# x laid out twice, the first LayerNorm folded into centred weights and a row factor, phase 1 and transition reordered

**Profile.** How to read it: one execution, slowest core, us unless ns; L and a number is a source line. 1 busy time by engine, 2 the same in 40 slices (tenths; PEclk the granted TensorE clock), 3 DMA queues, 4 the chain that set the end, 5 groups by cost and what they waited for, 6 DMA issues and landing times.

```text
span 1081.5 us, 16401 instructions
## 1 busy us (share of the span) xinstructions
PE 1002.7 (93%) x5425; PEld 627.0 (58%) x5425; DVE 807.0 (75%) x1631; ACT 491.0 (45%) x981; POOL 294.2 (27%) x354
## 2 busy tenths in 40 slices
PE   9888864999989999999999999999999999999996
PEld 8767643567656565655656564645555555556543
DVE  6888999897776959688596969586777878685332
ACT  5555734455454453454444344434343444443331
POOL 1333433231411223141232323242332313210100
PEclk9999966999999999999999999999999999999998
DMA  6011110100202002020100100101010101011000
GB/s 209 34 39 39 59 39 20 40 1 1 79 1 78 0 0 78 0 78 0 57 2 2 59 28 30 59 0 58 0 58 0 58 0 58 0 39 38 1 20 20
DMA packets 14129, 37.36 MB, mean 35 GB/s; under 512 B 3217, under 2 KB 5521, under 8 KB 14097
## 3 DMA queue, kind: packets, MB, share of 16 engines
q1 hardware_dynamic: 14096, 36.97, 10.3%
HBM read 28.58 MB, written 8.39 MB: 34 GB/s over the span
## 4 chain that ended last, share of the span: by engine, by line
PE 48%; DVE 33%; issue 12%; ACT 5%; DVEq 1%; ACTq 0%; DMA 0%; POOL 0%; POOLq 0%
PE ffp L347 23%; PE yp L347 12%; PE wp L347 11%; DVE att L1043 4%; DVE att L1038 4%; DVE v_lo L931 3%; DVE h_lo L931 3%; DVE att L1050 3%; DVE ln_stats L936 2%; DVE kv L985 2%; DVE qsc L1029 2%; PE acc L347 1%; ACT v_hi L710 1%; DVE ln_a_stats L936 1%; DVE k_lo L931 1%
## 5 line engine op out<-in xcount | busy, mean ns | idle before, releaser
L347 PE MATMUL ffp<-h_hi,w 128*128 128x512 f16 x1024 | 390.0, 381 | 10.1 <-DVE h_lo L931 9.9
L347 PE MATMUL ffp<-h_lo,w 128*128 128x512 f16 x1024 | 389.0, 380 | 0.0
L931 DVE SCALAR_TENSOR_TENSOR h_lo<-ffp,h_hi 128x512 f16<-128x512 f32 x192 | 131.0, 686 | 171.0 <-ACT h_hi L733 170.2
L733 ACT ACTIVATE h_hi<-ffp 128x512 f16<-128x512 f32 x192 | 113.8, 593 | 220.2 <-PE ffp L347 220.2
L347 PEld LDWEIGHTS ffp<-h_hi,w 128*128 128x128 f16 x1024 | 100.3, 98 | 139.4 <-DVE h_lo L931 16.0
L347 PEld LDWEIGHTS ffp<-h_lo,w 128*128 128x128 f16 x1024 | 100.6, 98 | 112.1 <-issue 1.1
L1368 POOL TENSOR_TENSOR qsc_lo<-qsc,qsc_hi 128x512 fp32r<-128x512 f32 x64 | 83.5, 1335 | 190.0 <-ACT qsc_hi L718 189.9
L1380 POOL TENSOR_TENSOR fo<-fo,x 128x1024 f32<-128x1024 f32 x16 | 38.0, 2374 | 300.4 <-ACT fo L745 300.4
L347 PE MATMUL yp<-w,h_hi 128*128 128x256 f16 x512 | 113.7, 273 | 5.6 <-DVE h_lo L931 5.6
L347 PE MATMUL yp<-w,h_lo 128*128 128x256 f16 x512 | 113.5, 273 | 0.0
L1043 DVE RECIPROCAL att<-att 128x512 f32<-128x512 f32 x32 | 107.3, 3352 | 1.0
(11 more groups left out here) (154 smaller groups left out, 1955.8 us busy)
## 6 DMA issues: line engine op xcount, KB each, us to landing
xa<-x SPq DMA_DIRECT2D x16, 512.0 KB, 3.4
pos_rows<-pos_rows_in SPq DMA_DIRECT2D x16, 512.0 KB, 4.8
x1n<-x SPq DMA_DIRECT2D x16, 512.0 KB, 5.4
out<-fo SPq DMA_DIRECT2D x16, 512.0 KB, 2.9
h_hi<-k SPq DMA_DIRECT2D x2, 512.0 KB, 6.9
qsc<-wkv_t SPq DMA_DIRECT2D x1, 512.0 KB, 5.7
h_lo<-k SPq DMA_DIRECT2D x1, 512.0 KB, 5.3
qsc<-wq_t SPq DMA_DIRECT2D x1, 256.0 KB, 5.2
```

Source lines behind the costliest of these rows:

```text
L347: return nc.tensor.matmul(dst, lhs, rhs, start=start, stop=stop)
L733: nc.scalar.activation(dst, hidden_bank(n)[:], ACT.Relu).then_inc(s_hh, 1)
L931: return nc.vector.scalar_tensor_tensor(out=dst, in0=src, scalar=scalar, in1=hi, op0=sign_op, op1=ALU.subtract)
```

**Old kernel.**

| | us |
|---|---|
| time, median of 3 runs (1081.15 to 1084.3) | 1082.59 |
| profiled execution, its span | 1081.5 |
| TensorE busy in it (93%) | 1002.7 |
| VectorE busy (75%) | 807.0 |
| ScalarE busy (45%) | 491.0 |
| GpSimd busy (27%) | 294.2 |

**Task.**

```python
x = x + ln(attn(ln(x)))
x = x + ln(ffn(ln(x)))

# attn: q = relu(x Wq^T + bq), k = relu(x Wk^T + bk), v = x Wv^T + bv, split into heads
idx = pi / 2 * arange(1, L + 1) / L
q_ = concat([q * sin(idx), q * cos(idx)]); k_ = concat([k * sin(idx), k * cos(idx)])
kv = einsum('nld,nlm->ndm', k_, v)
z = 1 / maximum(einsum('nld,nd->nl', q_, k_.sum(axis=1)), 1e-4)
out = (q_ @ kv) * z @ Wo^T + bo

# ffn: h = [x, -x]; h = 2 relu(s0 * h @ w0); h = 2 relu(s1 * h @ w1); h = s2 * h @ w2
# ln(x) = (x - mean) / sqrt(var + 1e-5)
```

**Patch.** The host passes x a second time as `xt`, feature-major in chunks. The LayerNorm of x is not computed ahead of the projections. The mean is taken out of the weights, W - mean(W over the input features), with a matmul by a matrix that holds 1/256 and a subtraction; the factor 1/sqrt(var + eps) is applied after the projection: in the bias pass of k, in the position factors of v (`pos_r`), and for q by a row that travels through memory (`r_dram`). The bias of v goes into the head matrices. TensorE has no transposes of x any more; the low part of x is made by GpSimd. q is kept raw, multiplied by the row factor on GpSimd, and gets bias and relu on ScalarE before the position factors. The weights w1 are converted by ScalarE instead of GpSimd. The loops over the chunks of phase 1 are written out, two of four sums of a chunk move into the next chunk, and the transition has a new order on all engines.

```diff
+        "xt": np.ascontiguousarray(a(L0_attn_x).reshape(NCH, P, T, E).transpose(0, 3, 2, 1)).reshape(NCH, E, CH),
...
+            def load_r(c):
+                src = r_dram[bass.ds(c, 1), :].to_broadcast([P, CH])
...
-            def transpose_x(a, banks=wp):
-                pe.wait_ge(s_xn, a * T + T)
-                for h in range(KE):
-                    for t in range(T):
-                        last = nc.tensor.transpose(banks[h][:, t * P:(t + 1) * P], xn[:, t, h * P:(h + 1) * P], ident[:])
-                    last.then_inc(s_xtp, 1)
...
+            def weight_means():
+
+                pe.wait_ge(s_wkvf, 16)
+                for k in range(KE):
+                    last = mm(wp[0][:], mean_l[:], wkv_f[:, k, :], k == 0, k == KE - 1)
+                last.then_inc(s_mean, 1)
...
-            with pe.Fori(0, NB) as a:
+            def project(a):
+
                 pe.wait_ge(s_xtl, a * KE + KE)
                 project_kv(a, 0, wide)
+                if not isinstance(a, int) or a > 0:
+                    sum_kv(a - 1, 2)
                 project_kv(a, 1, wide)
-                pe.wait_ge(s_wlo, 2)
-                project_q(a)
+                if not isinstance(a, int) or a > 0:
+                    sum_kv(a - 1, 3)
+                after(pe, s_q, a * KE)
+                pe.wait_ge(s_wlo, 2 * KE)
+                project_q(a, 0)
                 project_kv(a, 2, wide)
                 sum_kv(a, 0)
+                project_q(a, 1)
                 project_kv(a, 3, wide)
                 sum_kv(a, 1)
-                pe.wait_ge(s_q, a * KE + KE)
-                transpose_x(a + 1)
-                sum_kv(a, 2)
-                sum_kv(a, 3)
...
-            def norm_x(a):
-                after(act, s_xtp, a * KE)
-                norm(ln_a, a, xn, xa, s_xn)
...
+            def finish_q(c, pos):
+
                 for h in range(KE):
...
+                    act.wait_ge(s_qn, c * KE + h + 1)
+                    here = q_all[:, h, bass.ds(pos * CH, CH)]
+                    nc.scalar.activation(here, here, ACT.Relu, bias=bq_col[:, h:h + 1]).then_inc(s_qr, 1)
...
-                nc.vector.tensor_tensor(kv[:, b, :], banks[t % len(banks)][:], bkv_row[:], ALU.add).then_inc(s_kv, 1)
...
+                nc.vector.scalar_tensor_tensor(
+                    out=kf[:, b, :], in0=banks[t % len(banks)][:, 0:E], scalar=ln_a.rstd[:, buf(a), t:t + 1],
+                    in1=bkv_row[:, 0:E], op0=ALU.mult, op1=ALU.add).then_inc(s_kf, 1)
...
+            def scale_q(c, pos):
+
+                pool.wait_ge(s_rr, c * 16 + 16)
+                pool.wait_ge(s_q, c * KE + KE)
+                for h in range(KE):
+                    here = q_all[:, h, bass.ds(pos * CH, CH)].rearrange("p (t j) -> p t j", t=T)
+                    nc.gpsimd.tensor_tensor(here, here, r_row[:].rearrange("p (j t) -> p t j", t=T), ALU.mult
+                                            ).then_inc(s_qn, 1)
+
+            def split_x(a):
+
+                b = buf(a)
+                for h in range(KE):
+                    pool.wait_ge(s_xth, a * KE + h + 1)
+                    nc.gpsimd.tensor_tensor(xt_lo[b][:, h, :], xt_raw[:, h, :], xt_hi[b][:, h, :].bitcast(F32),
+                                            ALU.subtract).then_inc(s_xtl, 1)
```

More of the change, by code:

```diff
@@ L142, in build @@
         h2_hi = sb("h2_hi", [P, KF, CH], F16)
+        with (nc.sbuf_tensor("xt0_hi", [P, KE, CH], F32R) as xt0_hi,
+              nc.sbuf_tensor("xt0_lo", [P, KE, CH], F32R) as xt0_lo):
+            pass
         h2_lo = sb("h2_lo", [P, KF, CH], F16)
+        xt_hi = (xt0_hi, sb("xt1_hi", [P, KE, CH], F32R))
+        xt_lo = (xt0_lo, sb("xt1_lo", [P, KE, CH], F32R))
         fo = sb("fo", [P, T, E])
@@ L254, in build, with buf @@
         s_out = sem("out_ready")
+        def buf(a):
+            return a % 2 if isinstance(a, int) and a < NB + 2 else 1
         x_c = x.rearrange("(c p t) e -> c p (t e)", p=P, t=T)
@@ L314, in _ @@
             sp.dma_start(k2_u8[:, half:KF].bitcast(U32), k2[half * P:F].rearrange("(k p) f -> p k f", p=P)).then_inc(s_late, 16)
+            load_xt(2)
             load_x(2)
+            store_r(1, 1)
             load_rows(0)
+            load_r(0)
             load_xr(0)
-            with sp.Fori(3, NB + 1) as a:
+            for a in range(3, NB):
+                load_xt(a)
                 load_x(a)
+                store_r(a - 1, buf(a - 1))
+            load_xt(NB)
+            load_x(NB)
+            store_r(NB - 1, buf(NB - 1))
+            load_r(1)
             load_rows(1)
+            load_xt(NB + 1)
             load_x(NB + 1)
+            store_r(NB, buf(NB))
+            load_xt(NB + 2)
             load_x(NB + 2)
+            load_r(2)
             load_rows(2)
+            store_r(NB + 1, buf(NB + 1))
             load_xr(1)
+            load_r(3)
+            load_xt(NB + 3)
+            load_x(NB + 3)
+            store_r(NB + 2, buf(NB + 2))
             load_rows(3)
-            load_x(NB + 3)
+            load_r(4)
             store(0)
+            load_r(5)
             with sp.Fori(1, NB - 3) as f:
+                load_xt(f + (NB + 3))
                 load_x(f + (NB + 3))
+                store_r(f + (NB + 2), 1)
                 load_rows(f + 3)
@@ L332, in _ @@
                 store(f)
-            with sp.Fori(NB - 3, NCH - 3) as f:
+                load_r(f + 5)
+            store_r(NCH - 1, 1)
+            with sp.Fori(NB - 3, NCH - 5) as f:
+                load_rows(f + 3)
+                load_xr(f + 1)
+                store(f)
+                load_r(f + 5)
+            for f in (NCH - 5, NCH - 4):
                 load_rows(f + 3)
@@ L501, in _ @@
             attend(0, 1)
+            open_acc()
+            sum_kv(NB, 0)
+            sum_kv(NB, 1)
             attend(0, 2)
             attend(0, 3)
[L504 to L511, removed]
+            sum_kv(NB, 2)
+            sum_kv(NB, 3)
+            project_q(NB, 0)
+            project_q(NB, 1)
@@ L695, in keep_q, with split_x @@
-            def keep_q(a, pos):
-                for h in range(KE):
-                    act.wait_ge(s_qp, a * KE + h + 1)
-                    nc.scalar.activation(q_all[:, h, bass.ds(pos * CH, CH)], wp[h][:], ACT.Relu,
-                                         bias=bq_col[:, h:h + 1]).then_inc(s_q, 1)
-            def split_kv(a, t, pos):
+                                         scale=ln.rstd[:, 0, t:t + 1]).then_inc(done, 1)
+            def split_x(a, h, prev):
+                b = buf(a)
+                act.wait_ge(s_xtd, a * 16 + 16)
+                if prev is not None:
+                    act.wait_ge(s_kvp, (prev + 1) * T)
+                    act.wait_ge(s_qp, (prev + 1) * KE)
+                nc.scalar.activation(xt_hi[b][:, h, :], xt_raw[:, h, :], ACT.Copy).then_inc(s_xth, 1)
@@ L781, in _, with w1_part @@
-            with act.Fori(0, NB - 1) as a:
+            split_w(1, 0)
+            split_w(1, 1)
+            def w1_part(n):
+                m = slice(n * KF // 4, (n + 1) * KF // 4)
+                act.wait_ge(s_sc, 5)
+                act.wait_ge(s_late, 16 * LATE_LOADS)
+                nc.scalar.activation(w1[:, m], k1_u8[:, m], ACT.Identity, bias=ksc[:, 1:2], scale=ksc[:, 0:1],
+                                     saturate=False).then_inc(s_ffw, 1)
+            def project(a):
+                if a > 0:
+                    split_kv(a - 1, 3, wide)
+                split_x(a + 1, 0, a - 1 if a > 0 else None)
+                split_kv(a, 0, wide)
+                split_x(a + 1, 1, a - 1 if a > 0 else None)
+                split_kv(a, 1, wide)
+                if a == 0:
+                    act.wait_ge(s_first, 16 * FIRST_LOADS)
+                    nc.scalar.activation(wo_hi[:], wo_f, ACT.Copy).then_inc(s_whi, 1)
+                keep_q(a, a, (0,))
+                std(ln_a, a + 1)
+                split_kv(a, 2, wide)
+                if 2 <= a < 6:
+                    w1_part(a - 2)
+                keep_q(a, a, (1,))
@@ L782, in _ @@
+            for a in range(NB):
                 project(a)
-            split_q(0)
-            project(NB - 1)
+                if a == 5:
+                    finish_q(0, 0)
+                if a == 6:
+                    split_q(0)
             act.wait_ge(s_sc, 9)
+            split_kv(NB - 1, 3, wide)
+            finish_q(1, 1)
+            split_kv(NB, 0, ffp)
+            split_kv(NB, 1, ffp)
+            split_x(NB + 1, 0, NB - 1)
+            split_x(NB + 1, 1, NB - 1)
+            split_kv(NB, 2, (None, None, *wp))
@@ L799, in _ @@
             norm(ln_o, 0, ob, ob, s_on)
-            std(ln_a, NB + 2)
+            split_kv(NB + 1, 2, ffp)
             std(ln_2, 0)
             norm(ln_2, 0, ob, x1n, s_xn2)
+            split_kv(NB + 1, 3, ffp)
+            keep_q(NB + 1, 1)
+            split_x2(0)
+            split_x(NB + 2, 0, NB + 1)
+            split_x(NB + 2, 1, NB + 1)
             keep_x1(0)
-            split_kv(NB, 2, 0)
-            split_x2(0)
```

(141 more changed lines are left out.)

589 lines of the change are left out of this document (287 added, 302 removed).

**Predicted.** TensorE was to set phase 1's period, VectorE the transition's end, and TensorE to bound the combined stage. From 1082.6 us, savings of 21, 12 and 5 gave about 1044 us, between 1026 and 1064.

**Effect.** Slower: a run takes 2.7% more time than it did.

The changed kernel takes 1111.11 us (median of 4 runs, 1107.7 to 1115.6) against 1082.63 us: a ratio of 1.0267, 95% interval 1.0234 to 1.03. It is 28.5 us slower.

What follows compares the result with a forecast made beforehand.

Steps and rivals of the forecast that it cites:

- GpSimd's two new jobs per chunk fit into its idle time: In the combined stage: GpSimd's added work per chunk was to cost nothing, so only the removed transposes counted there.
- the factor's row as a transfer that costs nothing: Row factor of q through memory: no cost in the sum; its round trip appeared only in the slower case.
- Phase 1: forecast 21 us less: Phase 1: less TensorE and VectorE work and written-out loops save 2.6 us in each of eight chunks, 21 us.
- The period: Phase 1, time per chunk: 15.4 us before, expected near 12.8 us, set by TensorE.
- eight periods: Phase 1 counted as eight chunks, each giving back 2.6 us, 21 us in all.
- The reading of "issue": Phase 1, chain of waits: pieces of 2.9 us taken as the cost of a loop's turn; the loop is written out.
- Transition: forecast 12 us less: Transition: VectorE, busy 51.5 of 54 us, sets the end; its reduced work and a better clock save 12 us.
- The terms that the forecast subtracted: Transition, VectorE work: about 2.3 us less for each of three chunks, and a few us of the head matrices.
- Combined stage: forecast 5 us less: Combined stage: TensorE busy for 52.6 of 54 us, so only the removed transposes count, 5 us in all.
- Later chunks: forecast no change: Chunks after the combined stage: the change alters nothing there, 0 us.
- less idling and a higher clock: Transition: TensorE idle for 26 of 54 us at granted clock 0.68; less idling should keep it up, within 12 us.
- The way to slower: GpSimd's load and the row's round trip delay projections or queries 4 us in each of 16 chunks: 1108 us; slower 0.05.

**Why the prediction was wrong.**

The forecast was 1044 us, 38 less than before, with 0.92 for faster; measured are 28.5 us more.

**Main cause.** The row factor that q needs since the LayerNorm is no longer applied to x costs 26.3 us: with it left out the kernel takes 1084.8 us instead of 1111.1. Taken apart in three further steps, each by leaving more out:

| left out of the changed kernel | us | step |
|---|---|---|
| nothing | 1111.1 | |
| the factor's way through memory (store, broadcast load) | 1094.6 | 16.5 |
| and the wait of q's bias and relu for GpSimd | 1087.7 | 6.9 |
| and GpSimd's 32 multiplications | 1084.8 | 2.9 |
| and the length of w0's conversions (four pieces each) | 1079.5 | 5.3 |

Each time is a median with an interval of 1.3 to 3.6 us to either side, so the last two steps are known to little more than their sign and size. The second step also makes each multiplication shorter (1.12 us instead of 1.53). w0 are the weights of the first feed-forward layer, which GpSimd converts in two long instructions. What cutting them would give in the kernel before was not run.

The parts that remain (transposes gone, weights centred, phase 1 and transition reordered) give 2.5 us, where 38 were forecast. The factor and the two conversions therefore explain the loss against the kernel before, but only half of the distance to the forecast. With both out, phase 1 took 9.0 us less than before where 21 were forecast, the transition 7.7 more where 12 less were, the combined stage 0.6 less where 5 were, and the later chunks 0.9 less.

**The step that failed first: "GpSimd's two new jobs per chunk fit into its idle time", and the factor's row as a transfer that costs nothing.** GpSimd was busy for only 27% of the span, and it had room. But a share of busy time says nothing of who stands behind a job. The row's two transfers cost 16.5 us with the waits that belong to them. They share one queue with the x that is added to the attention output; GpSimd's wait for that x rose from 44.2 to 110.4 us, and fell to 77.1 without the row. But the wait of the same addition for ScalarE fell from 75.8 to 16.5 us in return, and that the late x is the whole of the 16.5 us was not isolated. The wait of q's bias and relu stands in ScalarE's program in front of the next hidden tiles (5.6 us once, TensorE 4.6 behind it). With ScalarE's steps for q only placed later the kernel took 1104.5 us, 6.6 less.

**Phase 1: forecast 21 us less, measured 1.8 more.** The period was right where nothing disturbed it: chunks 1, 4, 5 and 6 took 12.2 to 13.1 us from their first bias pass to the next one's, forecast was 12.8. Chunks 2 and 3 took 15.9 and 16.3 us because VectorE's `k_lo`, now directly in front of TensorE's sums, stood beside GpSimd's two w0 conversions (2.9 and 3.3 us instead of 0.41). Chunk 7 took 18.0, with ScalarE waiting for GpSimd's position factors in it and TensorE standing for 4.1 us, which it does without the factor too. With w0 in pieces phase 1 took 115.5 us, without the factor as well 113.2. The forecast also took the stage for eight periods, and it isn't. The seven periods from the first bias pass of chunk 0 to that of chunk 7 gave 11.2 us (96.1 after 107.3), even with the two long ones. But from there to the closing of the sums it took 21.9 us after 11.3, as two sums of chunk 7 now stand behind projections of chunk 8, and the first bias pass came 5.9 us after the first projection, where it had come after 3.5.

**The reading of "issue".** The forecast took the "issue" piece of 2.9 us in the chain of waits for a loop's turn, that writing the loop out would remove. It was the instruction `ln_a_d` of VectorE, which started at 43.69 us and ended at 46.75, as GpSimd's 4.10 us conversion did (42.63 to 46.73); alone it takes 0.17 us. The pieces of 2.5 to 2.6 us at 28.4, 59.5 and 75.0 us are the same instruction beside three other conversions. So in four of eight chunks some 2.6 us of VectorE's time, which the forecast counted as work and as a loop's turn, was GpSimd's doing. The sign of the coming loss was in the trace of before: there TensorE had projections to do meanwhile, and the change put `k_lo`, which TensorE's sums need at once, beside the two w0 conversions. Over both traces, 81 VectorE instructions ran more than 0.5 us beyond the shortest of their kind, and every one overlapped a GpSimd instruction and ended within 0.6 us after it. The Trainium skill says this under "SBUF — State Buffer", section "Who interferes with whom": a VectorE instruction with two SBUF inputs contends with a GpSimd instruction that reads SBUF, for a port pair that only one of them holds at a time. The trace agrees: `k_lo` has two inputs in SBUF, and two passes of `v_lo`, which the change lets read PSUM, took 0.87 us together right before it, beside the same conversion.

**Transition: forecast 12 us less, measured 10.5 more.** VectorE was rightly named as busy (90%), but its work was to fall by some 9 us and fell by 1.6, from 117.31 to 115.75 us. The terms that the forecast subtracted (bias passes, low part of x, head matrices) were met by others: the position factors of q took 11.2 us in 12 passes after 6.9 in 10, since two passes moved in from phase 1 and three were held for 1.0 us each beside GpSimd, and two passes of `ln_o_d` took 2.7 us instead of 0.3. VectorE is now not busy for 25.4 us of the stretch where it was for 13.3. The factor is the smaller part of this: without it the transition took 138.9 us instead of 141.1, and with w0 in pieces as well 138.3. So 7.7 us remain against the 130.6 of before, and their cause is open. What the traces show is that TensorE now waits for 13.7 us for `k_lo` ahead of the sums (14.7 with both costs out), waits that this stretch did not have before. An order nearer to the old one made it 7.6 us worse (148.7), so the new order isn't simply the culprit.

**Combined stage: forecast 5 us less, measured 10.3 more.** The transposes did leave, 32 of them from this stretch, but TensorE was busy for 307.7 us after 306.4, at a granted clock of 0.97 after 0.99, and stood for 20.8 us after 11.8. Without the factor's way through memory the stage takes 319.0 instead of 328.5 us, and without the factor 316.9, which is 1.3 less than before. Even then TensorE stands for 8.6 us ahead of the transposes of the second norm until `k_lo` is made, which it did not before.

**Later chunks: forecast no change, measured 2.0 us more.** Without the row's transfers they take 496.5 us instead of 499.9. Both are small beside what a single profiled stage varies by.

**The clock.** I expected less idling and a higher clock. TensorE's idle time grew from 67 to 90 us (sum of its gaps by stage), and the granted clock in phase 1 fell from 0.99 to 0.93: at each of its four waits of 2.6 to 4.6 us stands a stretch of 3.4 or 6.8 us at the lower level (1.2 GHz).

**The way to slower** that the forecast named (split, factor and weight parts on GpSimd, and the row's round trip) was the right one. It was sized at 4 us for each of 16 chunks, and the factor cost 1.6 (26.3 / 16). That its 1108 us lies near the measured 1111 is luck: a cost sized at 64 us stood against 38 of gains, while the costs measured are 26.3 and 5.3 against gains of 2.5. What failed was the 0.05: the gains on the other side were counted in full, although each is worth only what the next wait leaves of it.

**What to carry to other kernels.**

When a factor is moved from ahead of a product to behind it, price the way by which it reaches its new place: each transfer, each engine in between, and who stands behind them in the same queue or program. Put no pass that an otherwise saturated engine waits for, with two inputs in SBUF, beside a long GpSimd instruction; cutting two such instructions into four pieces each gave 11.2 us with no work removed (5.3 where the factor was out already). And ask of each "issue" piece in a chain what instruction lies in it: a small one that lasts 3 us is a wait in disguise. And cut stages where both kernels have done the same work, or a loss moves from one stage to the next.

**What was not expected of the hardware.**

GpSimd's conversion of 128x4096 bytes took 3.68 us in one instruction and 4.82 in four, and four pieces for it and for the second conversion were better by 8.5 us of phase 1. VectorE got in between them: the `k_lo` that had taken 2.88 and 3.25 us took 1.13 and 1.21.

Two small transfers for each chunk, a store of 2 KB and a broadcast load of 256 KB, with the waits that belong to them, cost 16.5 us at a mean DMA load of only 45 GB/s. Without them the packets fell from 23,095 to 18,486, and the kernel before had 14,129.
